# Two attention layers on eight cores: column rows copied by engines instead of DMAs, a fourth probability buffer, and later loading of layer 1's weights

## The chip, the cores and the metric

The kernel runs on the 8 cores of one Trainium2 chip. Each core computes one image of the batch, from the input to the output, and exchanges nothing with the others. The metric is the device time in microseconds (us) of the slowest core.

## The reference: what is computed

The input is 8 images of 32 x 32 positions with 192 channels, all in fp32. Two layers follow one another, each `x = x + attention(group_norm(x))`. The attention has 12 heads of 16 channels over all 1024 positions, with a relative position term added to the scores:

```python
attn = einsum('bqc,bkc->bqk', q * SCALE, k)
rel_h = einsum('bhwc,hkc->bhwk', r_q, Rh)      # Rh, Rw: rows of a table, chosen by the distance of query and key
rel_w = einsum('bhwc,wkc->bhwk', r_q, Rw)
attn = softmax(attn + rel_h[..., :, None] + rel_w[..., None, :])
out = (attn @ v) @ proj_w + proj_b
```

In layer 1 q, k and v also have a low-rank adapter (LoRA) of rank 4, which the kernel adds to the weights once.

## The kernel before

**The work of a core.** The 12 heads are 6 pairs, numbered 0 to 5. A score unit is one head's product of 128 keys with 1024 queries; a step is the two units of a pair for the same 128 keys, so a pair has 8 steps and a layer 48. For a step TensorE makes the scores (L566, four products of 512 columns), ScalarE their exponential into a ring of `P_RING = 3` probability buffers (L727), and TensorE the values with the sums (L576): four products, each with 32 stationary columns and 512 moving ones, into four groups of 32 PSUM partitions. Scores run up to `LEAD = 4` units ahead. An fp32 product stands in the trace as two weight loads and two MATMUL records.

**Relative positions inside the product.** The operand `q[i]` (two buffers, one for even and one for odd pairs) holds 128 rows: q and its remainder, 64 rows of the column term (32 high and 32 low ones, `COLUMNS` to `AGAIN`), and 16 rows of the row term. `k[i]` holds k and one-hot rows. There are four variants of `q[i]`, for the four blocks of key rows; they differ in the 16 last rows only, and DVE copies rows 0 to 112 from variant 0 to variants 1 to 3 (`spread`, L839, three casts; TensorE waits for each before the steps that read it).

**Stage before the pairs.** After normalisation and the q and k products (L513) come 16 units of relative products (L548), 8 for the row term and then 8 for the column term (w). A w unit has 4 lines; a line is one product with 128 stationary columns (32 offsets x 4 heads) and 96 moving ones. ScalarE rounds each unit into a high part (L702), DVE makes the low part (L821); `rel_lo` counts the latter. Then TensorE makes four units of v (L559, banks taken in turn) and DVE adds the bias (L832, `v_taken`).

**How operands reach q and k.** Output partitions are ordered with the head in the lowest place, so that a pair's rows lie two partitions apart, and only a DMA can gather them. For pairs 0 and 1, SyncE (SP) issues copies within SBUF: q (L401), k (L408), the row term of pair 0 (L416), and, once `rel_lo` is 16, the column term by `place_columns` (L390): three DMAs on SP, one on ScalarE's queue. The row term of pair 1 comes from DRAM. For pairs 2 to 5 all rows come from DRAM: GpSimd (POOL) stores the row term (L466, 3 x 1 MB, waited for as `h_stored`), the column term (L471, 2 x 1 MB, after pair 0's operands have landed), q (L474) and k (L475, 1 MB each), in this order on one queue; SP loads pair p+1 (`place_stored`, eight DMAs) when all scores of pair p-1 are made (`s_done`).

```python
    sp.wait_ge(S.rel_lo, REL_UNITS)
    place_columns(sp, t, S, 0, (0,))
    place_columns(sp, t, S, 1, (0, 1))
    place_rows(1, 1)
```

**Layer 1's weights.** POOL issues their six loads (L319 to L325) when variant 3 of pair 0 is spread. TensorE makes the three adapter products (L338) ahead of steps 4, 5 and 6 of pair 1; the first waits for the loads. DVE adds them, scales and splits the weights and sets the tables (L350 to L379) in pair 1, ahead of the spread for pair 2.

## Time and profile before

| what | us |
|---|---|
| median of 3 runs (lowest, highest) | 330.23 (327.23, 330.58) |
| the profiled execution | 329.37 |
| its span, slowest core (core 7) | 327.6 |
| spans of the 8 cores | 317.7 to 327.6 |
| busy on core 7: TensorE, ScalarE, DVE, POOL | 296.9, 230.8, 175.4, 35.4 |
| mean granted TensorE clock of core 7 | 0.969 |

The profile is one execution; its page and the rows below are of core 7 unless a row says otherwise. The span runs from a core's first to its last instruction, and the device time is 1.8 us longer here. PE is TensorE's matmul side, PEld its weight loads, ACT ScalarE, SPq, POOLq and ACTq the queues' own instructions.

### The profile page before, as it was taken

The numbers are of one execution on the slowest core, as the hardware profiler recorded it, in microseconds if no ns is written. First come the engines' busy times: TensorE is split into PE (matmuls) and PEld (weight loads), VectorE is DVE, ScalarE is ACT, GpSimd is POOL, SyncE is SP. The second block draws the span as 40 slices with busy tenths as digits, with TensorE's granted clock in tenths as the row PEclk, the third lists the DMA queues.
The fourth block names the chain that finished last, engine by engine and source line by source line (L and its number), as shares of the span: only waits on it lengthen the run. The fifth ranks groups of instructions, "written<-read, shape, count | busy, mean of one in ns | idle before, by whom it ended". The sixth has DMA issues, their size and how long they took to land.

```text
span 327.6 us, 4349 instructions; the slowest of 8 cores (317.7 to 327.6 us)
## 1 busy us (share of the span) xinstructions
PE 296.9 (91%) x1665; PEld 159.2 (49%) x1665; DVE 175.4 (54%) x333; ACT 230.8 (70%) x273; POOL 35.4 (11%) x45
## 2 busy tenths in 40 slices
PE   2599967997999998999999999399999999999992
PEld 1489964442444442444338899234434444444320
DVE  2699644064177644745178976404637373837070
ACT  1178525898369998999617954289989999999911
POOL 5307206200000000000000550310000000000000
PEclk9999997999599999999999999789999999999997
DMA  7409897998167395800000699895949394920003
GB/s 170 82 6 147 192 356 221 269 229 194 39 103 122 67 140 101 130 17 1 0 3 0 102 126 374 233 318 215 147 72 160 64 167 55 166 57 2 0 0 104
DMA packets 12635, 40.52 MB, mean 124 GB/s; under 512 B 2664, under 2 KB 3544, under 8 KB 11584
## 3 DMA queue, kind: packets, MB, share of 16 engines
q1 hardware_dynamic: 9216, 24.14, 41.3%
q0 software_dynamic: 3120, 15.44, 14.3%
q10 hardware_dynamic: 272, 0.60, 0.7%
q8 instruction: 14, 0.23, 0.3%
q14 instruction: 13, 0.11, 0.1%
HBM read 18.41 MB, written 15.47 MB: 103 GB/s over the span
## 4 chain that ended last, share of the span: by engine, by line
PE 64%; DMA 23%; DVE 5%; SPq 3%; POOL 2%; issue 1%; ACT 1%; POOLq 0%
PE scores L566 23%; PE acc L576 20%; DMA k<-scratch_k 7%; DMA lora_b<-in_L_lora_b 7%; PE scores L548 7%; PE scores L513 6%; DMA q<-split 6%; DMA v_bias<-in_L_v_bias 3%; PE scores L484 2%; PE acc L548 2%; PE scores L583 2%; DVE late L864 1%; PE acc L583 1%; PE acc L338 1%; SPq L408 1%
## 5 line engine op out<-in xcount | busy, mean ns | idle before, releaser
L727 ACT ACTIVATE probs_ring<-scores 128x1024 f32<-128x1024 f32 x192 | 180.6, 1034 | 42.4 <-PE scores L566 42.2
L566 PE MATMUL scores<-q,k 128*128 128x512 f32 x384 | 113.6, 428 | 12.2 <-DMA q<-split 10.3
L566 PEld LDWEIGHTS scores<-q,k 128*128 128x128 f32 x384 | 68.4, 195 | 86.4 <-ACT probs_ring L727 38.4
L576 PE MATMUL acc<-probs_ring,v 128*32 128x512 f32 x768 | 99.0, 610 | 0.0
L839 DVE CAST q<-q 112x2048 fp32r<-112x2048 f32 x36 | 42.0, 1223 | 65.2 <-DMA k<-scratch_k 38.5
L576 PEld LDWEIGHTS acc<-probs_ring,v 128*32 128x32 f32 x768 | 17.5, 109 | 41.2 <-issue 27.6
L864 DVE TENSOR_TENSOR late<-acc,inverses 32x512 f32<-32x512 f32 (+1 forms) x48 | 33.0, 687 | 1.5
L845 DVE STREAM_TRANSPOSE turned<-acc 128x512 f32<-128x512 f32 x12 | 8.6, 716 | 36.8 <-PE acc L576 36.8
L462 POOL CAST q<-q_both 128x512 fp32r<-128x512 f32 x12 | 12.2, 1063 | 139.4 <-DVE q_both L815 139.4
L513 PE MATMUL scores<-split 96*128 96x512 f32 x72 | 18.9, 423 | 0.0
L513 PEld LDWEIGHTS scores<-split 96*128 96x128 f32 x72 | 14.6, 205 | 3.6 <-DVE split L804 0.4
L484 PE MATMUL scores<-averages 96*96 96x192 f32 x48 | 12.2, 411 | 4.2 <-DMA averages<-in_averages 4.2
L852 DVE RECIPROCAL recips<-turned 32x16 f32<-32x16 f32 x48 | 11.8, 245 | 1.5
L484 PEld LDWEIGHTS scores<-averages 96*96 96x96 f32 x48 | 9.3, 207 | 5.5 <-DMA averages<-in_averages 4.2
L737 ACT ACTIVATE x<-acc 96x512 f32<-96x512 f32 x2 | 1.2, 594 | 14.6 <-DVE stats L1078 7.8
L548 PE MATMUL scores<-q,table_w 128*128 128x96 f32 x96 | 11.0, 275 | 0.0
L548 PE MATMUL scores<-q_both,table_h 128*128 128x96 f32 x96 | 11.0, 275 | 0.0
L548 PEld LDWEIGHTS scores<-q,table_w 128*128 128x128 f32 x96 | 10.9, 192 | 0.0
L548 PEld LDWEIGHTS scores<-q_both,table_h 128*128 128x128 f32 x96 | 10.9, 192 | 0.0
L583 PE MATMUL scores<-late,proj_w 128*96 128x512 f32 (+1 forms) x24 | 10.4, 616 | 0.0
L697 ACT ACTIVATE q_both<-scores,qk_bias 64x512 fp32r<-64x512 f32 x12 | 8.2, 685 | 2.6 <-PE scores L513 2.4
L685 ACT ACTIVATE std<-acc,eps 96x2 f32<-96x2 f32 x2 | 0.5, 260 | 13.5 <-PE acc L497 13.5
(91 smaller groups left out, 213.0 us busy)
## 6 DMA issues: line engine op xcount, KB each, us to landing
scratch_h<-probs_ring POOLq DMA_DIRECT2D x6, 1024.0 KB, 10.3
q<-scratch_h SPq DMA_DIRECT2D x20, 256.0 KB
scratch_w<-split POOLq DMA_DIRECT2D x4, 1024.0 KB, 9.6
q<-scratch_w SPq DMA_DIRECT2D x8, 512.0 KB
k<-scratch_k SPq DMA_DIRECT2D x24, 128.0 KB
scratch_q<-q_both POOLq DMA_DIRECT2D x2, 1024.0 KB, 15.6
scratch_k<-late POOLq DMA_DIRECT2D x2, 1024.0 KB, 16.9
q<-scratch_q SPq DMA_DIRECT2D x8, 256.0 KB
```

Of the source, the lines that this page charges most:

```text
L462: nc.gpsimd.tensor_copy(turned, lines).then_inc(S.q_turned, 1)
L484: nc.tensor.matmul(t.banks[NC2 * NHALF - 1][0:CH, 0:2 * CH], t.averages[:, 0, :], t.averages[:].rearrange("p a c -> p (a c)"), start=True, ...
L513: last = nc.tensor.matmul(t.banks[u], (t.w_hi, t.w_lo)[w_part][:, c, bass.ts(tile, 128)], (t.x_hi, t.x_lo)[x_part][:, c, half(n)], start=( ...
L548: last = nc.tensor.matmul(dst, table, window(is_w, line), start=(i == 0), stop=(i == REL_LINES - 1), skip_group_check=True)
L566: last = nc.tensor.matmul(dst[:, half(n)], t.k[p % 2][:, e, bass.ts(s, 128)], t.q[p % 2][:, e, s // COLBLOCKS, half(n)], start=True, stop= ...
L576: last = nc.tensor.matmul(t.acc[p % 2][head_block(n, e), :], t.v[:, 2 * p + e, s, :], probs[:, e, half(n)], start=(s == 0), stop=(s == KTI ...
L583: return nc.tensor.matmul(dst, proj_w[rows, c, CH * oc:CH * (oc + 1)], t.heads[rows, c, queries], start=start, stop=stop)
L727: nc.scalar.activation(t.probs[n % P_RING][:, e, :], score_buffer(t, m)[:], ACT.Exp, bias=-SHIFT).then_inc(S.exp_done, 1)
L839: nc.vector.tensor_copy(t.q[p % 2][0:MAIN, :, v, :], t.q[p % 2][0:MAIN, :, 0, :].bitcast(F32)).then_inc(S.spread, 1)
L845: nc.vector.transpose(t.turned[:], acc[:]).then_inc(S.sums_turned, 1)
L852: nc.vector.reciprocal(t.recips[block, :], sums).then_inc(S.inverted, 1)
L864: nc.vector.tensor_tensor(t.heads[first:first + rows, chunk, half(n)], acc[block, :], t.inverses[block, :], ALU.mult).then_inc(S.behind_se ...
```

## The change

- The w table is laid out head by head. A line of a w unit is now four products, one for each head, with 32 stationary columns and 96 moving ones, into PSUM partitions 0, 32, 64 and 96 on. So a head's 32 offsets lie on 32 neighbouring partitions.
- The four column DMAs of pairs 0 and 1 are gone. ScalarE copies pair 0's high part and DVE its low part, each in two halves (after w units 4 and 8), two copies a half. DVE makes pair 1's four copies after pair 0's spread. TensorE and `spread` wait for `w_placed`. The count of operand DMAs for pairs 0 and 1 falls from 9 to 7.
- POOL stores the w rows as soon as `rel_lo` is 16, no longer after pair 0's operands.
- v units 0 to 3 use the two accumulator banks. Units 0 and 1 come before the first scores, unit 2 after two score units, unit 3 after three. Variant 1 of pair 0 is spread after v unit 1. The wait for all of v stands ahead of the first values.
- The ring has four probability buffers; the third to be used shares its memory with `x_whole`, and waits for the v products instead of `h_stored`.
- Layer 1's weights are loaded after pair 2's operands have landed; the adapter products come ahead of steps 3, 4 and 5 of pair 3, and DVE's work on the weights in pair 3 behind the spread for pair 4.
- The copies of q and k for pair 1 are issued where they were issued before.

```diff
-P_RING = 3
+P_RING = 4
+V_BANKS = (6, 7, 6, 7)
+HALF_W = (3 * REL_UNITS // 4, REL_UNITS)
+ADAPTED = 3
@@ operand_loads
-    return sum(9 if m < 2 else 8 for m in range(p % 2, p + 1, 2))
+    return sum(7 if m < 2 else 8 for m in range(p % 2, p + 1, 2))
@@ Tiles
-        self.x_whole = sb("x_whole", [CH, NC2, N])
+        self.x_or_probs = sb("x_or_probs", [128, NC2, N])
-        self.table_w = sb("table_w", [128, SPAN, HEADS4])
+        self.table_w = sb("table_w", [128, HEADS4, SPAN])
-        self.probs = [self.probs_ring[:, P_RING - 1 - i] for i in range(P_RING)]
+        self.probs = [self.probs_ring[:, 2], self.probs_ring[:, 1], self.x_or_probs[:], self.probs_ring[:, 0]]
@@
-def place_columns(eng, t, S, p, parts):
...
+def columns_of(t, p, e, part):
+
+    at, source = COLUMNS + SIDE * part, SIDE * (EACH * (p % 2) + e)
+    return t.q[p][at:at + SIDE, e, 0, :], t.w_parts[part][source:source + SIDE, 0, :].bitcast(F32)
+
+
+def half_columns(t, g, e, part):
+
+    return (a.rearrange("p (v g n) -> p v g n", v=VARIANTS, g=COLBLOCKS)[:, :, g] for a in columns_of(t, 0, e, part))
@@ sync_layer
-    place_columns(sp, t, S, 0, (0,))
-    place_columns(sp, t, S, 1, (0, 1))
@@ pool_layer
     pool.wait_ge(S.rel_lo, REL_UNITS)
-    pool.wait_ge(S.operands[0], 16 * operand_loads(0))
@@ tensor_layer
             if is_w:
-                table = t.table_w[:, SIDE - 1 - line:2 * SIDE - 1 - line].rearrange("p o h -> p (o h)")
-                dst = bank[:, bass.ts(i, LINE)].rearrange("p (u n) -> p u n", u=QUADS)
+                for h in range(HEADS4):
+                    table = t.table_w[:, h, SIDE - 1 - line:2 * SIDE - 1 - line]
+                    dst = bank[bass.ts(h, SIDE), bass.ts(i, LINE)].rearrange("p (u n) -> p u n", u=QUADS)
+                    last = nc.tensor.matmul(dst, table, window(is_w, line),
+                                            start=(i == 0), stop=(i == REL_LINES - 1), skip_group_check=True)
...
+    for u in range(V_UNITS // 2):
+        value_products(u)
+    pe.wait_ge(S.rel_lo, REL_UNITS)
+    pe.wait_ge(S.w_placed, 2 * EACH * COLBLOCKS)
...
-    begun = ahead(0, LEAD)
+    begun = ahead(0, 2)
+    value_products(2)
+    begun = ahead(begun, 1)
+    value_products(3)
+    begun = ahead(begun, LEAD - begun)
+    pe.wait_ge(G.late_loaded, LATE_LOADS)
     for n in range(STEPS):
         p, s = divmod(n, KTILES)
+        if n == 0:
+            pe.wait_ge(S.v_taken, V_UNITS)
@@ scalar_layer
-    act.wait_ge(S.rel_lo, REL_UNITS)
-    place_columns(act, t, S, 0, (1,))
+        if u + 1 in HALF_W:
+            act.wait_ge(S.rel_hi, u + 1)
+            for e in range(EACH):
+                dst, src = half_columns(t, HALF_W.index(u + 1), e, 0)
+                nc.scalar.activation(dst, src, ACT.Copy).then_inc(S.w_placed, 1)
...
+            elif n == 2:
+                act.wait_ge(S.v_done, V_UNITS)
             else:
-                act.wait_ge(S.h_stored[QUADS - 1 - n], 16)
+                act.wait_ge(S.h_stored[(2, 1, None, 0)[n]], 16)
@@ vector_layer
+        if u + 1 in HALF_W:
+            dve.wait_ge(S.rel_lo, u + 1)
+            for e in range(EACH):
+                dst, src = half_columns(t, HALF_W.index(u + 1), e, 1)
+                nc.vector.tensor_copy(dst, src).then_inc(S.w_placed, 1)
...
+        if u == 1:
+            spread(0, (1,))
...
-    spread(0)
+    spread(0, range(2, VARIANTS))
+    for part in range(2):
+        for e in range(EACH):
+            dst, src = columns_of(t, 1, e, part)
+            nc.vector.tensor_copy(dst, src).then_inc(S.w_placed, 1)
...
-        elif p == 1:
-            if "weights" in hooks:
-                dve.wait_ge(S.w_stored, 32)
-                hooks["weights"]()
+        elif p == ADAPTED and "adapters" in hooks:
+            hooks["adapters"]()
...
         if p + 1 < PAIRS:
-            spread(p + 1)
+            spread(p + 1, range(1, VARIANTS))
+        if p == ADAPTED and "weights" in hooks:
+            dve.wait_ge(S.w_stored, 32)
+            hooks["weights"]()
         normalise(p)
@@ pool_program
-        pool.wait_ge(S[0].spread, VARIANTS - 1)
+        pool.wait_ge(S[0].v_taken, V_UNITS)
+        pool.wait_ge(S[0].operands[0], 16 * operand_loads(2))
         load_weights(pool, t, io[1], W[1])
@@ tensor hooks
-        hooks = {(1, 4): lambda: adapters(0), (1, 5): lambda: adapters(1), (1, 6): lambda: adapters(2), (2, 0): adapters_taken}
+        hooks = {(ADAPTED, 3): lambda: adapters(0), (ADAPTED, 4): lambda: adapters(1), (ADAPTED, 5): lambda: adapters(2),
+                 (ADAPTED + 1, 0): adapters_taken}
```

## Rows read from the trace of the kernel before

**Rows 1.** The page: the span, and the engines' busy time
```profile
span 327.6 us, 4349 instructions; the slowest of 8 cores (317.7 to 327.6 us)
...
PE 296.9 (91%) x1665; PEld 159.2 (49%) x1665; DVE 175.4 (54%) x333; ACT 230.8 (70%) x273; POOL 35.4 (11%) x45
```

**Rows 2.** The chain that ended last: start us, us, what
```profile
42.31 9.13 DMA q<-split
...
58.05 23.65 DMA lora_b<-in_L_lora_b
...
200.76 9.03 DMA q<-split
```

**Rows 3.** Timeline: TensorE around layer 0's first scores, and at the first adapter product
```profile
43.63 2.76 PE L559 MATMUL scores<-w,x_whole 96*128 96x192 f32 x16
...
51.58 3.43 PE L566 MATMUL scores<-q,k 128*128 128x512 f32 x8 [5.18 <-DMA q<-split]
...
81.83 1.56 PE L338 MATMUL acc<-lora_b,lora_a 4*96 4x192 f32 x4 [1.94 <-DMA lora_b<-in_L_lora_b]
```

**Rows 4.** Windows: engines' busy us (instructions), granted clock, DMA share, GB/s
```profile
51.60:54.90 3.30, 3.30 (x8) 2.36 (x8) 3.30 (x3) 2.03 (x3) 2.91 (x3) 0.56 0.56 215
...
81.80:88.60 6.80, 6.77 (x20) 3.49 (x21) 0.62 (x2) 2.10 (x3) 0.00 (x0) 0.50 0.15 50
```

**Rows 5.** Timeline: w products, and value products in four column groups
```profile
35.64 5.52 PE L548 MATMUL scores<-q,table_w 128*128 128x96 f32 x48
...
62.24 0.16 PEld L576 LDWEIGHTS acc<-probs_ring,v 128*32 128x32 f32 x8 [0.36 <-issue]
62.24 1.92 PE L576 MATMUL acc<-probs_ring,v 128*32 128x512 f32 x16
```

**Rows 6.** TensorE's own semaphore instructions by source line, 81.6 to 82.0 us
```profile
L334 PEldq EVENT_SEMAPHORE  x1: 51/51/51, 81.7 to 81.7; - x1
...
L635 PEldq EVENT_SEMAPHORE  x1: 51/51/51, 81.9 to 81.9; - x1
```

**Rows 7.** Tiles split and q: min/median/max ns, first and last start
```profile
L702 ACT ACTIVATE split<-scores x12: 492/492/492, 36.7 to 199.6; 128x384 fp32r<-128x384 f32 x12
...
L839 DVE CAST q<-q x36: 1216/1222/1229, 51.5 to 294.5; 112x2048 fp32r<-112x2048 f32 x36
```

**Rows 8.** Timeline: DVE's v units 0 and 1, first values, first scores of pair 1
```profile
43.02 1.57 DVE L832 TENSOR_TENSOR v<-acc,v_bias 128x96 f32<-128x96 f32 x8 [0.73 <-PE acc L559]
...
54.94 1.06 PE L576 MATMUL acc<-probs_ring,v 128*32 128x512 f32 x8
...
68.99 1.76 PE L566 MATMUL scores<-q,k 128*128 128x512 f32 x6
```

**Rows 9.** The chain: an adapter product at full clock, and a late spread
```profile
91.34 0.83 PE acc L338 x4
...
95.97 1.15 DVE q L839
```

**Rows 10.** Timeline: stores and loads of the row term, layers 0 and 1
```profile
35.45 2.14 POOL L466 DMA_DIRECT2D scratch_h<-probs_ring  x3 [3.60 <-DVE probs_ring L821]
...
52.38 16.40 SPq L416 DMA_DIRECT2D q<-scratch_h  x4
...
65.67 3.50 DVE L839 CAST q<-q 112x2048 fp32r<-112x2048 f32 x3 [10.62 <-DMA q<-scratch_h]
...
221.01 3.50 DVE L839 CAST q<-q 112x2048 fp32r<-112x2048 f32 x3 [7.46 <-DMA q<-scratch_h]
```

**Rows 11.** Windows: the stretch of the stores and column DMAs, columns as in rows 4
```profile
36.00:52.00 16.00, 10.81 (x80) 10.55 (x79) 7.40 (x25) 4.77 (x9) 1.60 (x4) 0.97 0.94 295
```

**Rows 12.** Timeline of layer 1: SP's loads, and DVE when pair 2's operands land
```profile
210.73 17.32 SPq L416 DMA_DIRECT2D q<-scratch_h  x4
...
243.09 1.23 DVE L839 CAST q<-q 112x2048 fp32r<-112x2048 f32 x1 [6.58 <-DMA k<-scratch_k]
```

**Rows 13.** Steady stretch of layer 1: windows, columns as in rows 4
```profile
243.00:259.40 16.40, 16.29 (x96) 6.90 (x96) 8.91 (x16) 14.77 (x17) 0.00 (x0) 1.00 0.67 112
```

More of the change, by code:

```diff
@@ L378, in set_tables @@
         nc.vector.tensor_tensor(t.table_h[:, :, e], rows, head.broadcast_to((128, HSPAN, VARIANTS, HALVES)), ALU.mult)
[L379 to L380 removed]
+    head = t.own_head[:].rearrange("p (e g) -> p g e", g=HALVES).unsqueeze(3)
+    rows = t.table_rows[:, 1, :].unsqueeze(1).unsqueeze(1)
+    last = nc.vector.tensor_tensor(t.table_w[:].rearrange("p (g e) o -> p g e o", g=HALVES), rows.broadcast_to((128, HALVES, EACH, SPAN)),
+                                   head.broadcast_to((128, HALVES, EACH, SPAN)), ALU.mult)
     last.then_inc(W.table_set, 1)
[L386 to L391 removed]
+def columns_of(t, p, e, part):
[3 more added lines that the diff above has]
+    return (a.rearrange("p (v g n) -> p v g n", v=VARIANTS, g=COLBLOCKS)[:, :, g] for a in columns_of(t, 0, e, part))
 def sync_layer(nc, sp, t, S, G, scratch, exact):
@@ L547, in tensor_layer, with value_products @@
                 dst = bank.rearrange("p (u g r c) -> p u g r c", u=QUADS, g=COLBLOCKS, r=REL_LINES)[:, :, :, i]
-            last = nc.tensor.matmul(dst, table, window(is_w, line),
-                                    start=(i == 0), stop=(i == REL_LINES - 1), skip_group_check=True)
+                last = nc.tensor.matmul(dst, table, window(is_w, line),
+                                        start=(i == 0), stop=(i == REL_LINES - 1), skip_group_check=True)
         last.then_inc(S.rel_done, 1)
-    for u in range(V_UNITS):
-        unit = QK_UNITS + REL_UNITS + u
-        pe.wait_ge(S.rel_lo, REL_UNITS + u - 7)
+    def value_products(u):
+        if u < V_UNITS // 2:
+            pe.wait_ge(S.rel_lo, REL_UNITS - len(t.banks) + u + 1)
+        else:
+            pe.wait_ge(S.v_taken, u - V_UNITS // 2 + 1)
         pe.wait_ge(S.x_whole, NC2)
@@ L558, in tensor_layer @@
             for c in range(NC2):
[L559 removed]
+                last = nc.tensor.matmul(t.banks[V_BANKS[u]][:, C * s:C * (s + 1)], t.x_whole[:, c, bass.ts(2 * u + s, 128)],
                                         t.w[:, c, 2 * C:3 * C], start=(c == 0), stop=(c == NC2 - 1))
         last.then_inc(S.v_done, 1)
[L562 removed]
     def score_unit(p, e, s, dst, stop):
@@ L821, in vector_layer, with spread @@
         nc.vector.tensor_tensor(low, src, high.bitcast(F32), ALU.subtract).then_inc(S.rel_lo, 1)
+        if u + 1 in HALF_W:
[3 more added lines that the diff above has]
+                nc.vector.tensor_copy(dst, src).then_inc(S.w_placed, 1)
+    def spread(p, variants):
+        dve.wait_ge(S.operands[p % 2], 16 * operand_loads(p))
+        if p < 2:
+            dve.wait_ge(S.w_placed, 2 * EACH * COLBLOCKS + 2 * EACH * p)
+        for v in variants:
+            nc.vector.tensor_copy(t.q[p % 2][0:MAIN, :, v, :], t.q[p % 2][0:MAIN, :, 0, :].bitcast(F32)).then_inc(S.spread, 1)
     dve.wait_ge(G.ones_set, 2)
     for u in range(V_UNITS):
-        bank = t.banks[(QK_UNITS + REL_UNITS + u) % len(t.banks)]
+        bank = t.banks[V_BANKS[u]]
         dve.wait_ge(S.v_done, u + 1)
@@ L833, in vector_layer @@
         last.then_inc(S.v_taken, 1)
-    def spread(p):
-        dve.wait_ge(S.operands[p % 2], 16 * operand_loads(p))
-        for v in range(1, VARIANTS):
-            nc.vector.tensor_copy(t.q[p % 2][0:MAIN, :, v, :], t.q[p % 2][0:MAIN, :, 0, :].bitcast(F32)).then_inc(S.spread, 1)
+        if u == 1:
+            spread(0, (1,))
     def normalise(p):
```

37 lines of the change are left out of this document (17 added, 20 removed).

## The prediction

> **What bounds the kernel now.** The page gives TensorE busy 296.9 of 327.6 us [rows 1]: it works nearly all the time, so time is won only where it stands, runs slowly, or does less. In the steady stretch one pair takes it 16.4 us of which 16.29 are busy, while ScalarE has 14.77 us of work and the DMAs 67% of the stretch [rows 13]. Nothing in the change touches the 16.4 us, and a fourth probability buffer cannot shorten a loop that TensorE sets. So I went on to the chain, read for pieces that are not TensorE's [rows 2]: 9.13 us of the column DMAs in layer 0 and 9.03 us in layer 1, and 23.65 us for an adapter load. The timeline shows the first: TensorE ends its v products at 43.63 + 2.76 = 46.39 us and stands until 51.58, released by `q<-split` [rows 3]. The windows show what follows a pause: the granted clock is 0.50 to 0.56, the lower of the two levels, 1.2 GHz [rows 4]. In layer 0 the stretch from 51.60 costs 3.3 us for 8 score products; layer 1 has the same picture, shifted by 200.76 - 42.31 = 158.45 us [rows 2].
>
> **The w stage.** Before, 48 w records take 5.52 us, 0.112 us each to the start of the next, and a unit of 8 takes 0.89 us [rows 5]. After, a unit has 32 records of a quarter of the width. The nearest rows are the value products, the same fp32 records with 32 stationary columns into four column groups: 16 records of 512 columns take 1.92 us, which is four rounds of 0.43 (four records side by side), and 8 weight loads start within 0.16 us [rows 5]. So 96 columns are 0.08 us a round, with starting four records some 0.09, and a unit has 8 rounds: 0.70 us. Bounds: 0.65 us (0.08 us a round, nothing lost), which DVE and ScalarE would then come near to setting, and 32 x 0.112 = 3.6 us if short records did not overlap. I take 0.70, 1.5 us less per layer, since the four-group rows show the very form; 0.89 (nothing gained) stays in the range.
> Can TensorE's sequencer feed 32 loads and 32 products in 0.70 us, 11 ns each? One place shows it: a semaphore instruction at 81.7 (L334) and the next one at 81.9 (L635) [rows 6]; in the program 4 adapter records and 8 value records, each with a weight load, lie between them. 24 instructions in at most 0.3 - 0.05 us are 10 ns each or less.
> The Trainium skill, "TensorE: Matmul & The Clock Gate", section "Wait — 56ns, not 53.3ns?", has a rule that speaks against the change: with hardware decoding off the sequencer spends about 62 ns on each MATMUL. By it a unit would take 32 x 0.062 = 1.98 us and the two layers 20 us more than I count. Rows 6 disagree with it here, since 12 such records would have needed 0.74 us; its condition does not hold in this trace.
>
> **The column rows.** In each layer four DMAs go and 12 copies of 32 partitions come: 4 on ScalarE and 4 on DVE for pair 0 (512 elements each), 4 on DVE for pair 1 (1024). ScalarE's: 492 ns for 384 elements, so between 0.49 and 0.66 us, taken 0.6; DVE's: 1222 ns for 2048, so 0.31 for 512, with a fixed part 0.35 (up to 0.6) [rows 7]. The two after w unit 4 push ScalarE 1.2 us behind; it then does a unit in 0.55 us where TensorE needs 0.70 and is nearly even at the end. From w's start, 33.8: TensorE is through at 39.4; ScalarE's unit 8 ends about 40.8 and its last two copies at 42.0; DVE's the same. Meanwhile v units 0 and 1, each 1.35 us (16 records in 2.76 [rows 3]), keep TensorE until 42.1. The first scores start at 42.1 instead of 51.58. ScalarE's load of the exponential's table, hidden under the DMA wait today, now lies behind its copies; the first values, below, are 5 us behind the first scores and hide it.
> v units 2 and 3 (2.7 us) now come between the scores, and the first values wait for all of v. DVE: units 0 and 1 1.57 us [rows 8], variant 1 of pair 0 1.2 us [rows 7], units 2 and 3 2 x 0.8, to about 47.2. First values: 47.2 instead of 54.94 [rows 8], **7.7 us** sooner. The same sum in layer 1 gives 8.0 (there the clock stays low longer before), and the rest of its slow stretch 0.3 more: **8.3 us**. Pair 1's column copies are 4 x 0.6 us on DVE before its first normalisation; DVE waits 10.62 us there now [rows 10], so nothing is late. The copies of pair 1's q and k do not move at all: 0.
>
> **Layer 1's weights.** The first adapter product waits 1.94 us [rows 3], the end of the 23.65 us load [rows 2], and brings a stretch of 6.8 us at clock 0.50, in which TensorE, busy 6.77, does 3.4 us' worth of work [rows 4]. After, the loads lie two pairs ahead of their use: 1.9 + 3.4 = 5.3 us go. The products themselves stay, 0.83 us each at full clock [rows 9]. The spread for pair 2 starts at 95.97 behind DVE's work on the weights, and its first cast stands on the chain for 1.15 us [rows 9], of which I count 0.6 as gained (0 to 1.15); the work now lies behind the spread for pair 4, where only the normalisation follows, needed a whole pair later. **5.9 us** together. Other cores have their low clock elsewhere and no wait for the adapter, but the longest are only 3 us behind core 7, so the new longest core should be near the same sum.
>
> **What is late next: the DMAs.** All the cover above is DMA time. The stores of the row term are issued from 35.45 us and SP gets past `h_stored` only at 52.38 [rows 10]; the DMAs are 94% busy at 295 GB/s between [rows 11]. Without the 1.05 MB of column DMAs that is 3.6 us sooner, 48.8. Pair 1's row term then took 13.3 us in layer 0 (52.38 to 65.67) and 10.3 in layer 1 (210.73 to 221.01) [rows 10, 12]: 59 to 62. TensorE wants it at 68.99 - 7.7 = 61.3 [rows 8]. Wait: 0 to 2.5, taken 0.5. The w, q and k stores (4.2 MB) now follow without a pause; with pair 1's 0.5 MB they take 16 us at 295 GB/s [rows 11] and end at about 65, where pair 2's loads start at 59.7 (pair 0's scores all made, 7.7 us sooner than 67.4, the end of SP's wait inside the 16.40 us of rows 10). In layer 1 before, pair 2's loads needed 243.09 - 226.7 = 16.4 us (SP's fourth `q<-scratch_h` is over at 228.05 and the two take 1.4) [rows 12], exactly one pair's time, so each us of overlap with stores is a us of waiting: 0 to 3, taken 1.1 in each layer. Pair 3's loads in layer 0 share the DMAs with layer 1's weights (0.7 MB in small pieces): 0 to 3, taken 1.5. Sum: **+4.2 us** (0.5 to 11, the upper end if pair 1 in layer 1 waits as well). The fourth buffer's part: the third step's probabilities no longer need the last row store, which at 48.8 would be about 1 us late; counted in the above as no wait.
>
> **Sum** against the profiled execution: 327.6 - 7.7 - 8.3 - 5.9 + 4.2 = 309.9 us of span, and 329.37 - 327.6 = 1.8 around it: 311.7, say **312 us**. The profiled execution lies 0.9 us under the median of the runs shown, which changes nothing in it.
>
> **Rivals.**
> (a) The DMAs become the bound of the first three pairs: pair 1's row term waits behind the stores, which now stand ahead of it, until these end (about 65), 4 us late in each layer, and pair 2 follows late. For it: DMA share 0.94 before the pairs even start, and stores queued earlier. Against: today the same stores are issued in the same microseconds as those loads, and the loads still land in 10.3 us. Price: +4 per layer over my sum: 320 us. Chance 0.19.
> (b) The w stage gains nothing: a unit stays at 0.89 us and the first scores start at 43.7, 1.6 us later in each layer: 315. For it: ScalarE and DVE need 0.5 to 0.6 us a unit as it is, and now the copies too. I count it to the forecast's own range.
> (c) The other side, slower: the short products in four groups do not overlap, or are fed too slowly. Place: w units, 16 in the two layers. Price: 16 x (u - 0.70) us for a unit of u; from u = 0.70 + 18/16 = 1.8 us, 57 ns a record, the whole gain is gone, and at 3.6 the time is 312 + 46 = 358 us. For it: no row shows 32 different weight loads in so short a time, and a 62 ns record lands just there, at 332. Against: rows 5 and 6. Chance 0.04 for slower, 0.02 for about equal.
> (d) The change doesn't do what it says: pair 1's q and k copies are where they were, and the later load of the weights may only move the wait into pair 3, if pair 2's operands land late, and the low clock with it. Then 5.3 us of the gain are lost: 317. Against: loads issued about 77 and used about 98, and the 23.65 us were spent behind 4 MB of stores. Chance 0.07.
> Forecast (306 to 317): 0.68.
>
> **Numbers.** About 1% is what a measurement of this kernel can tell from no change. Faster by over 1% (under 327): forecast, (a), (d): 0.94; within: 0.02; slower: 0.04. The range runs from 306 (waits 0.5 instead of 4.2 and a little more from the low clock) to 320 (b with half of a, or a): it leaves out 0.2, most of it above.
>
> **What would show it.** In the profile after: no wait for `q<-split`; a w unit of about 0.7 us and TensorE going from v products to scores without a pause at about 42 us, clock 1.00 throughout from there; first values near 47; pair 1's first scores near 61; no wait at L338; waits for `q<-scratch_h` and `k<-scratch_k` of 1 to 2 us in pairs 1 to 3. Wrong would be: a w unit above 1 us, a pause over 3 us at pair 1 or 2, or a low clock inside the pairs. Then the steps on the w stage, on the DMAs, or on the clock have failed, in this order.

## The result, and the profile after

The changed kernel takes 342.11 us (median of 4 runs, 340.78 to 342.71), the kernel before 330.38 us beside it (4 runs). The ratio is 1.039, with a 95% interval of 1.035 to 1.043: **slower by 3.9%**. I had predicted 312 us, with 306 to 320 as the range. The sign was wrong too. In some executions the cores of one die run several per cent longer at a lower clock; such executions are left out of the ratios below, though not out of the medians.

The page of the changed kernel first, its span and engines, to be read beside [rows 1]:

```profile
span 340.9 us, 5141 instructions; the slowest of 8 cores (330.9 to 340.9 us)
...
PE 295.6 (87%) x2049; PEld 157.0 (46%) x2049; DVE 184.3 (54%) x349; ACT 236.0 (69%) x281; POOL 34.6 (10%) x45
```

TensorE is busy 1.3 us less than before and the span is 13.3 us longer: in sum, the loss is standing time. The list of waits says on what (engine, line, what it waited for; us in total, times, longest):

```profile
DVE q L862 <- DMA q<-scratch_h: 36.5, 2, 18.3
...
PE scores L577 <- DMA q<-scratch_h: 22.0, 2, 11.1
...
PE scores L577 <- DMA q<-probs_ring: 4.8, 2, 2.6
```

Two waits of 11 us, one a layer, for `q<-scratch_h`: pair 1's row term. Two of 2.4 us on average for `q<-probs_ring`: pair 0's. The chain has the first as two pieces:

```profile
51.56 25.11 DMA q<-scratch_h
...
123.30 0.82 PE acc L343 x4
...
214.43 23.74 DMA q<-scratch_h
```

Two loads that took 13.3 and 10.3 us before [rows 10, 12] take 25.1 and 23.7. The adapter products (L343) have no wait in front of them. The timeline of layer 0, all engines, puts the pieces in order:

```profile
34.10 1.53 PE L553 MATMUL acc<-q,table_w 128*32 128x96 f32 x64
...
35.32 1.37 SPq L426 DMA_DIRECT2D q<-probs_ring  x2
...
35.45 3.48 PE L553 MATMUL scores<-q,table_w 128*32 128x96 f32 x159
...
39.28 0.93 PE L553 MATMUL scores<-q,table_w 128*32 128x96 f32 x33 [0.35 <-issue]
...
40.14 2.87 PE L571 MATMUL acc<-w,x_or_probs 96*128 96x192 f32 x16
...
41.63 1.56 POOL L478 DMA_DIRECT2D scratch_w<-split  x2 [3.89 <-DVE split L849]
...
45.22 2.04 PE L577 MATMUL scores<-q,k 128*128 128x512 f32 x4 [2.21 <-DMA q<-probs_ring]
...
50.84 17.92 SPq L426 DMA_DIRECT2D q<-scratch_h  x4
...
53.32 1.07 PE L587 MATMUL acc<-probs_ring,v 128*32 128x512 f32 x8 [0.42 <-issue]
...
76.71 1.22 PE L577 MATMUL scores<-q,k 128*128 128x512 f32 x2 [10.93 <-DMA q<-scratch_h]
```

The w stage lasts from 34.10 to 40.14 and pair 0's first scores start at 45.22. TensorE has pair 0's last scores made at 65.8, and pair 1's start at 76.71. The windows show what the DMAs did meanwhile (columns as in [rows 4]; the last three numbers are granted clock, DMA share and GB/s):

```profile
41.00:46.00 5.00, 2.79 (x15) 2.43 (x14) 3.56 (x12) 2.51 (x4) 2.68 (x4) 0.86 1.01 356
46.00:52.00 6.00, 6.00 (x20) 5.52 (x20) 1.08 (x5) 2.96 (x3) 0.00 (x0) 0.54 1.05 308
52.00:76.70 24.70, 13.36 (x77) 5.64 (x75) 5.78 (x11) 12.30 (x13) 0.00 (x0) 0.83 0.48 148
...
76.70:82.50 5.80, 5.79 (x20) 2.60 (x24) 3.49 (x3) 2.54 (x3) 0.00 (x0) 0.53 0.44 147
```

Here is the surprise. Until 52 us the DMAs are full, at 308 to 356 GB/s. Then, with stores still under way and, from 65.8, TensorE waiting for a load, they fall to less than half: share 0.48, 148 GB/s. A load that is late behind a crowd would be late on full DMAs. On this core the pause before pair 0 is followed by a stretch at 0.54 of the clock and the one at pair 1 by 0.53, close to the lower of the two levels, 1.2 GHz. Not every pause is: cores 0, 2, 3, 5 and 6 paused 1.5 to 2.2 us before pair 0 and then ran at 1.00 from 46 to 52 us, and so did core 4 itself after its pause of 2.6 us in layer 1. Core 0's window:

```profile
46.00:52.00 6.00, 5.58 (x33) 3.44 (x35) 4.54 (x12) 3.85 (x5) 0.00 (x0) 1.00 1.02 264
```

What is slow is the storing of the w rows, two stores of 1 MB a layer. The view of the tile `scratch_w`, of before and then of after (us from the issue to the landing, smallest, median and largest of the kernel's four stores of the w rows):

```profile
DMA to landing us min/median/max: 6.3/9.6/16.1
```

```profile
DMA to landing us min/median/max: 6.0/19.7/35.1
```

The two stores of a layer raise one semaphore, and the view takes its 16th step for the first landing and its 32nd for the second. So only the later one says that the rows are stored: 35.1 us after the issue in layer 0 and 32.9 in layer 1, where it was 16.1 and 11.6 before. The minimum and the median mix in the earlier count.

The page's table of queues for POOL's queue (packets, MB, share of 16 engines), after, has 4656 packets, where before it and x1 below have 3120 for the same bytes (in the trace the additional ones are of 4 bytes each):

```profile
q0 software_dynamic: 4656, 15.44, 14.9%
```

**Theory A**, formed from these rows. The change has also reordered the scratch copy of the w rows, in lines that the diff ahead of the prediction leaves out:

```diff
-scratch["w"][...].rearrange("o e g u n -> (o e g) u n")
+scratch["w"][...].rearrange("o g e u n -> (g e) o (u n)")
-"w": dram("w", [2 * SIDE, EACH, HALVES, QUADS - 1, N])
+"w": dram("w", [2 * SIDE, HALVES, EACH, QUADS - 1, N])
```

The store now writes the pattern `(g e) o (u n)`, whose slowest dimension has 4 entries (two halves by two heads); before it was `(o e g)`, 128 entries. By the theory a store with a slowest dimension of 4 is dealt to 4 of the 16 DMA engines. These stay busy with it for up to 35 us, and pair 1's loads, which use all 16, finish only when their shares on the busy engines have. No view shows the single DMA engines, so this had to be tried.
The Trainium skill, "DMA: Bandwidth & Descriptors", section "Why a DMA increments its semaphore by 16 and not by 1", has the rule: the number of engines is the largest k up to 16 that divides the size of the slowest dimension (of size above 1) of both patterns. For 128 entries against 4 that gives k = 4; for the store of before, 16. The landing times above agree with it.

The trace's semaphore events fit the theory more closely. The q store, which follows the w stores on POOL's queue, raises its semaphore in two halves: on the eight cores eight steps come between 47.5 and 51.8 us and the other eight between 64.1 and 81.6. In x1 (its longest core) all sixteen come between 58.8 and 64.8. If each step stands for one of the 16 DMA engines, which the trace does not tell, half of the engines were held up, four for each of the two w stores; the DMA share of 0.48 fits that.

A table of where layer 0 and layer 1 stood, from the timelines of the longest core of each kernel: when pair 0's first scores start, and then the time from one pair's first scores to the next one's. x1 and x9 are experiments below.

```
us               before    after      x1       x9
L0 pair 0 at      51.6      45.2     46.4     43.8
L0 pair 0 to 1    15.8      31.5     21.7     19.0
L0 pair 1 to 2    23.3      18.9     16.4     18.1
L0 pair 2 to 5    51.9      52.5     55.3     51.6
to L1 pair 0      67.3      61.5     62.4     61.1
L1 pair 0 to 1    16.6      28.6     20.9     19.0
L1 pair 1 to 2    16.6      18.4     17.9     17.0
L1 pair 2 to 5    49.1      49.4     49.2     53.5
to the end        35.4      34.9     35.0     34.8
sum              327.6     340.9    325.2    317.9
```

After against before: the two starts of a layer give 6.4 and 5.8 us and the step from pair 1 to 2 in layer 0 gives 4.4; the steps from pair 0 to pair 1 cost 15.7 and 12.0, the rest 2.2 together. In these two, v units 2 and 3, which now stand between pair 0's scores, are 4.7 us (at the lower clock) and 2.9, and the waits 10.9 and 11.1. In layer 1 that is 2.0 us more than the step costs: there the kernel before ran this step's first products at the lower clock and the changed kernel does not.

### The profile page after: what moved, and what is told of

It reads as the page before. It is cut to its first block, busy times and chain, and to the rows that moved or that the text cites. A ratio compares the mean times of both kernels' runs of the same rounds, so it can differ in the third digit from the quotient of the medians.

```text
span 340.9 us, 5141 instructions; the slowest of 8 cores (330.9 to 340.9 us)
## 1 busy us (share of the span) xinstructions
PE 295.6 (87%) x2049; PEld 157.0 (46%) x2049; DVE 184.3 (54%) x349; ACT 236.0 (69%) x281; POOL 34.6 (10%) x45
## 3 DMA queue, kind: packets, MB, share of 16 engines
q1 hardware_dynamic: 8736, 22.57, 35.1%
q0 software_dynamic: 4656, 15.44, 14.9%
## 4 chain that ended last, share of the span: by engine, by line
PE 62%; DMA 28%; DVE 3%; SPq 3%; POOL 1%; issue 1%; ACT 1%
PE scores L577 24%; PE acc L587 22%; DMA q<-scratch_h 14%; DMA scratch_h<-probs_ring 8%; PE scores L520 5%; DMA k<-scratch_k 3%; PE scores L558 3%; DMA v_bias<-in_L_v_bias 2%; PE scores L491 2%; PE scores L594 2%; DVE late L901 1%; PE acc L594 1%; PE acc L558 1%; POOL scratch_h L474 1%; PE acc L343 1%
## 5 line engine op out<-in xcount | busy, mean ns | idle before, releaser
L755 ACT ACTIVATE probs_ring<-scores 128x1024 f32<-128x1024 f32 x144 | 137.4, 1035 | 37.9 <-PE scores L577 37.9
L577 PE MATMUL scores<-q,k 128*128 128x512 f32 x384 | 115.0, 429 | 27.6 <-DMA q<-scratch_h 22.0
L587 PE MATMUL acc<-probs_ring,v 128*32 128x512 f32 x576 | 72.3, 600 | 0.8 <-issue 0.8
L755 ACT ACTIVATE x_or_probs<-scores 128x1024 f32<-128x1024 f32 x48 | 46.5, 1022 | 19.5 <-PE scores L577 19.5
L587 PEld LDWEIGHTS acc<-probs_ring,v 128*32 128x32 f32 x576 | 13.7, 108 | 32.3 <-issue 28.5
L587 PE MATMUL acc<-x_or_probs,v 128*32 128x512 f32 x192 | 27.3, 643 | 0.0
L520 PEld LDWEIGHTS scores<-split 96*128 96x128 f32 x72 | 14.8, 207 | 3.7 <-DVE split L832 0.4
L571 PE MATMUL acc<-w,x_or_probs 96*128 96x192 f32 x64 | 13.4, 364 | 0.0
L571 PEld LDWEIGHTS acc<-w,x_or_probs 96*128 96x128 f32 x64 | 12.4, 217 | 0.9
L558 PEld LDWEIGHTS scores<-q_both,table_h 128*128 128x128 f32 x96 | 10.9, 192 | 0.0
```

What stands on the lines that cost most here:

```text
L520: last = nc.tensor.matmul(t.banks[u], (t.w_hi, t.w_lo)[w_part][:, c, bass.ts(tile, 128)], (t.x_hi, t.x_lo)[x_part][:, c, half(n)], start=( ...
L558: last = nc.tensor.matmul(dst, table, window(is_w, line), start=(i == 0), stop=(i == REL_LINES - 1), skip_group_check=True)
L571: last = nc.tensor.matmul(t.banks[V_BANKS[u]][:, C * s:C * (s + 1)], t.x_whole[:, c, bass.ts(2 * u + s, 128)], t.w[:, c, 2 * C:3 * C], sta ...
L577: last = nc.tensor.matmul(dst[:, half(n)], t.k[p % 2][:, e, bass.ts(s, 128)], t.q[p % 2][:, e, s // COLBLOCKS, half(n)], start=True, stop= ...
L587: last = nc.tensor.matmul(t.acc[p % 2][head_block(n, e), :], t.v[:, 2 * p + e, s, :], probs[:, e, half(n)], start=(s == 0), stop=(s == KTI ...
L755: nc.scalar.activation(t.probs[n % P_RING][:, e, :], score_buffer(t, m)[:], ACT.Exp, bias=-SHIFT).then_inc(S.exp_done, 1)
```

## Experiments

Ratios are to the kernel before on the same chip, with 95% intervals; experiments on different chips are compared by their ratios. x1 to x4 shared one chip (before: 328.24 us), x5 to x8 a second (328.57), x9 to x12 a third (328.97).

**x1_rows16: the same order of entries, with a slowest dimension of 128.** The scratch tensor is laid out so that `g`, `e` and `o` lie side by side and merge.

```diff
-"w": dram("w", [2 * SIDE, HALVES, EACH, QUADS - 1, N])
+"w": dram("w", [2, HALVES, EACH, SIDE, QUADS - 1, N])
-pool.dma_start(scratch["w"][SIDE * part:SIDE * (part + 1)].rearrange("o g e u n -> (g e) o (u n)"),
+pool.dma_start(scratch["w"][part].rearrange("g e o u n -> (g e o) (u n)"),
```

A pair's load of its w rows becomes two DMAs for one.

> The changed kernel with another layout of the stored w rows: the store's slowest dimension has 128 entries instead of 4, and pair p+1's w rows are loaded by two DMAs instead of one. Theory A (the store lies on only 4 of the 16 DMA engines, and what shares those engines waits): each half of the store lands about 10 us after its issue, not 20; the wait of 11 us for pair 1's row term goes to 0 to 2 us in both layers, the low-clock stretches of 13.7 us with it; DMA share over 0.8 from 52 to 65 us; time 312 to 320 us. Theory B (any store issued before pair 1's row load delays it, wherever it lies): the wait stays at 8 us or more and the time at 335 us or more.

Measured 326.59 us, ratio 0.9957 (0.9927 to 0.9987). The store lands in a median of 14.4 us, with no stragglers (view of the tile), and POOL's queue has a third fewer packets:

```profile
DMA to landing us min/median/max: 11.8/14.4/18.3
```

```profile
q0 software_dynamic: 3120, 15.44, 15.0%
```

The windows from 52 to 64 us, after and then x1, show the same work on TensorE and twice the traffic:

```profile
52.00:64.00 12.00, 11.58 (x67) 5.18 (x65) 5.77 (x10) 9.24 (x10) 0.00 (x0) 1.00 0.52 131
```

```profile
52.00:64.00 12.00, 11.59 (x68) 5.62 (x68) 5.76 (x10) 9.52 (x10) 0.00 (x0) 0.97 0.93 263
```

By the ratios (1.039 and 0.9957) this one pattern was worth 4.3%, some 14 us, and the loss is explained. The gain is not yet there: theory A had said 312 to 320, and 0 to 2 us for the wait at pair 1, which is 1.2 to 5.2 us in layer 0 over the eight cores. Pair 1's row load still takes 14 us, and pair 0's is late (timeline of x1's TensorE):

```profile
46.42 2.05 PE L580 MATMUL scores<-q,k 128*128 128x512 f32 x4 [2.78 <-DMA q<-probs_ring]
...
68.13 0.72 PE L580 MATMUL scores<-q,k 128*128 128x512 f32 x2 [1.18 <-DMA q<-scratch_h]
```

**x6_heads: 16 engines in another way.** The changed kernel with its own scratch layout and loads; each store is cut in four of 32 rows, so that the slowest dimension is 32.

```diff
-pool.dma_start(scratch["w"][SIDE * part:SIDE * (part + 1)].rearrange("o g e u n -> (g e) o (u n)"), ...)
+for h in range(HEADS4):
+    g, e = divmod(h, EACH)
+    pool.dma_start(scratch["w"][SIDE * part:SIDE * (part + 1), g, e].rearrange("o u n -> o (u n)"), ...)
```

> The changed kernel, scratch layout and loads as they are, but each half of the w store cut into four DMAs, one for a head, each with 32 rows as slowest dimension. Theory A (4 of 16 engines): like x1_rows16, 324 to 329 us, pair 1's wait 1 to 5 us; POOL issues 6 DMAs more, 4 us. Rival D (what made x1_rows16 faster was its other layout in DRAM or its two loads): no gain, 340 us or more.

Measured 329.1 us, ratio 1.0015 (0.9984 to 1.0047), at the upper end of theory A's 324 to 329. The addresses written and the loads are those of the changed kernel; only the patterns of the store differ. That rejects the rival by which the places in the scratch copy were at fault.

**x2_store_late: the rival that the store's time of issue is at fault.** The w store used to wait for pair 0's operands and now goes at once (41.6 us, 52.0 before). Here it waits until pair 1's operands have landed.

```diff
+pool.wait_ge(S.operands[1], 16 * operand_loads(1))
 for part in range(2):
     pool.dma_start(scratch["w"][SIDE * part: ...
```

> The changed kernel with its own store pattern, but the w rows are stored only when pair 1's operands have landed. Theory A: pair 1 no longer waits for its row term (0 to 2 us), but the store still needs 20 us and more, so that it ends about 85 us and pair 2 waits 5 to 12 us instead, at its w rows; 330 to 342 us. Theory B (only the order matters): pair 1 waits no longer and pair 2 at most 2 us; 312 to 320 us.

Measured 353.26 us, ratio 1.0772 (1.0713 to 1.0830), well above both numbers. Pair 1 no longer waits and pair 2 does, for more:

```profile
96.48 1.22 PE L578 MATMUL scores<-q,k 128*128 128x512 f32 x2 [14.79 <-DMA k<-scratch_k]
```

The stores are slow here too, 25.0 us until both have landed. Theory A's direction is kept, its size here was too small.

**x3_rows16_late: x1 with the same late store.**

> Both: the other layout, and the store after pair 1's operands. Theory A: no more than 1 to 2 us away from x1_rows16 in either direction, as the store on all engines takes about 10 us wherever it starts, with some wait at pair 2 (q and k stores then end near 75 us). Theory B: faster than x1_rows16 by 10 us or more.

Measured 335.53 us, ratio 1.0267 (1.0188 to 1.0345): neither number. Theory A had wanted at most 2 us against x1, and it is 9 us slower. With 16 engines the wait at pair 2 is 8.6 us for 14.8, but it is there:

```profile
89.93 1.22 PE L581 MATMUL scores<-q,k 128*128 128x512 f32 x2 [8.59 <-DMA k<-scratch_k]
```

So holding the stores back costs time even on 16 engines: the q and k stores stand behind them on the same queue, and all 4 MB have to be away before pair 2's loads.

**x4_before_early: the kernel before, with the early w store alone.**

```diff
 pool.wait_ge(S.rel_lo, REL_UNITS)
-pool.wait_ge(S.operands[0], 16 * operand_loads(0))
```

> The kernel before, with only its w store moved to where the change has it (as soon as the last w unit is split, not after pair 0's operands). Its store has 128 rows as slowest dimension. Theory A: within 1% of the kernel before (the column DMAs may land 1 to 3 us later, as the stores share all engines with them). Theory B: slower by 5 us or more in each layer, as pair 1's row term comes 10 us late.

Measured 330.23 us, ratio 1.0060 (1.0022 to 1.0098): the early issue with the 128-row pattern costs 0.6%, some 2 us, within theory A's 1%. It does not account for a loss of 3.9%.

**x5_direct: x1, with pair 1's row term out of the queue behind the stores.** It is copied from the tile in which it was made (as pair 0's is), instead of waiting for the store to the scratch copy and loading from there; the store of its quad goes, since nobody reads it any more. ScalarE's fourth step, which overwrites the tile, waits for the copy.

```diff
-source = (scratch["h"][...] if p else t.h_parts[part][0:128:HALVES, 0, :])
+source = (scratch["h"][...] if p > 1 else t.h_parts[part][p:128:HALVES, 0, :])
-for u in range(QUADS - 1, -1, -1):
+for u in range(QUADS - 1, 0, -1):
     pool.dma_start(scratch["h"][u]...)
```

> x1_rows16, and pair 1's row term is copied from the SBUF rows themselves as soon as the last w unit is split; the first third of the row-term store (1 MB) is left out, as nothing reads it then, and the fourth ring buffer waits for that copy. Theory A (in x1_rows16 the rest of the wait at pair 1, 1 to 5 us, is the load standing behind 3 MB of row stores and beside 4 MB of others): pair 1 waits for nothing, its first scores come 17.4 us after pair 0's (19.6 to 22.5 in x1_rows16), 4 to 8 us faster than x1_rows16 in all: 318 to 323 us. Theory C (the DMAs' total work binds, whoever goes first): the wait moves to pair 2, and the time is within 2 us of x1_rows16.

Measured 323.34 us, ratio 0.9824 (0.9757 to 0.9890), just above what A expected (318 to 323), and faster than both kernels. The wait at pair 1 is gone. What is left is at pair 0 (1.5 to 2.5 us) and, on some cores, at pairs 2, 3 and 5; it is longest at pair 3 on core 6:

```profile
100.10 1.22 PE L580 MATMUL scores<-q,k 128*128 128x512 f32 x2 [4.82 <-DMA k<-scratch_k]
```

**x7_weights_early: x1 with layer 1's weights loaded and used as before.**

```diff
-pool.wait_ge(S[0].v_taken, V_UNITS)
-pool.wait_ge(S[0].operands[0], 16 * operand_loads(2))
+pool.wait_ge(S[0].spread, VARIANTS - 1)
 load_weights(pool, t, io[1], W[1])
...
-hooks = {(ADAPTED, 3): ..., (ADAPTED, 4): ..., (ADAPTED, 5): ..., (ADAPTED + 1, 0): adapters_taken}
+hooks = {(1, 4): ..., (1, 5): ..., (1, 6): ..., (2, 0): adapters_taken}
```

> x1_rows16 with layer 1's weights loaded and used where the kernel before does it (loads after pair 0's spread, adapter products in pair 1, DVE's work ahead of the spread for pair 2). By my prediction's step: 3 to 6 us slower than x1_rows16, with a wait of some us at the first adapter product on some cores and 0.6 us before pair 2's spread. Rival: no difference beyond 1 us, since only one core of eight had that wait in the kernel before and the pauses at pair 1 have given the loads their time.

Measured 328.56 us, ratio 1.0001 (0.9971 to 1.0031). Against x1, on another chip, the later loading looks worth 0.4%, with intervals that overlap; even their far ends differ by 1.0%, 3.4 us, so it is not the 5.9 us of my sum. On core 7 pair 1 waits 7 us; the weights now load beside its rows:

```profile
68.51 1.22 PE L580 MATMUL scores<-q,k 128*128 128x512 f32 x2 [7.08 <-DMA q<-scratch_h]
```

This kernel has all of the change but the moved weights, with the store mended, and stands exactly where the kernel before stands. What is gained at the start of a layer is lost again, mostly at pair 1: TensorE waits there 2.9 to 9.1 us in layer 0 and up to 3.2 in layer 1.

**x8_direct_rows_first: x5, with the row-term stores held until pair 0's operands have landed.**

```diff
 pool.wait_ge(S.rel_lo, REL_UNITS // 2)
+pool.wait_ge(S.operands[0], 16 * operand_loads(0))
 for u in range(QUADS - 1, 0, -1):
```

> x5_direct, and POOL issues the row-term stores only when pair 0's operands have landed. Theory A: pair 0's row term lands before the v units 0 and 1 are made, the pause of 2 to 2.8 us before the first scores and the low clock after it go, 2 to 5 us a run faster than x5_direct. Rival: ScalarE's first exponential then waits for the first store instead, and the time is that of x5_direct or up to 3 us more.

Measured 330.35 us, ratio 1.0072 (1.0038 to 1.0106), 2.5% above x5's ratio. Pair 0's scores wait 0.6 us at most, where they waited 1.8 to 2.5 in x5, and then ScalarE stands: its first probabilities go to a tile that is still being stored (ScalarE's timeline).

```profile
50.53 1.94 ACT L762 ACTIVATE probs_ring<-scores 128x1024 f32<-128x1024 f32 x2 [8.34 <-DMA scratch_h<-probs_ring]
```

**x9_direct_weights_early: x5 with the weights as before** (the edit of x7).

> The kernel with the direct copy of pair 1's row term (x5), with layer 1's weights loaded and used as in the kernel before (loads once pair 0 is spread, adapters in pair 1). It prices the later loading where no wait at pair 1 hides it. Against the same kernel with the weights as before but pair 1's rows through the scratch copy the price was 2.0 us. Theory A (the prediction's step, 1.9 us of wait and 3.4 us of low clock, and 0.6 for the cast, is whole once the wait at pair 1 is gone): 5 to 6 us slower than x5, 328 to 330 us, and a wait for lora_b of about 2 us in pair 1 or 2. Theory B (the wait for lora_b belonged to the old order of the stores and is gone with it; the low clock of the two versions lies at other pauses): 0 to 2.5 us slower than x5, 323 to 326 us, no wait for lora_b over 0.5 us.

Measured 318.85 us (317.80 to 322.07), ratio 0.9716 (0.9621 to 0.9811): the fastest kernel of the study, and neither theory's number. I had expected 0 to 6 us on top of x5; it came out 3.6 us below it (0.9716 against 0.9824, intervals that overlap a little). POOL issues the weights' loads at 53 us, and TensorE comes to the adapter products at 75 without a wait. First POOL's timeline, then TensorE's:

```profile
53.02 0.67 POOL L324 DMA_DIRECT2D w<-in_L_qkv_w  x1 [10.14 <-DVE q L868]
```

```profile
62.27 1.20 PE L580 MATMUL scores<-q,k 128*128 128x512 f32 x4
...
75.16 0.89 PE L343 MATMUL acc<-lora_b,lora_a 4*96 4x192 f32 x4
```

At 62.27 the first two of the four score products are pair 0's and the last two, from about 62.8, pair 1's: no pause between the pairs. Set beside x7 (1.0001), which differs from it in pair 1's rows alone, those rows, with the 1 MB store that falls away with them, were worth 2.85%, 9.4 us. One price of the early weights is seen too: DVE does its work on them ahead of the spread for pair 2, and TensorE stands 0.55 us for it in the middle of pair 2, on nearly every core.

**x10_direct_ring3: x5 with three probability buffers.**

```diff
-P_RING = 4
+P_RING = 3
-self.probs = [ring[:, 2], ring[:, 1], self.x_or_probs[:], ring[:, 0]]
+self.probs = [ring[:, 2], ring[:, 1], ring[:, 0]]
```

> x5 with three probability buffers instead of four: step 2 of layer 0 and 1 then writes the buffer from which pair 1's row term is copied, and waits for that copy to land. Theory A (the prediction's: TensorE sets the loop, the fourth buffer is worth nothing in the pairs; only the first steps count): within 0.5% of x5, 322 to 325 us, with a wait of ScalarE of 0 to 2 us at step 2 of each layer. Theory B (the fourth buffer lets ScalarE run ahead over TensorE's pauses and takes waits out of the pairs): 327 us or more, the pair's period longer than 16.4 us.

Measured 326.77 us, ratio 0.9907 (0.9864 to 0.9951), 0.8% above x5, with intervals that overlap: between the two. The pair's period is still 16.3 us where nothing waits, so the fourth buffer does nothing inside the pairs, as A says. What the trace shows is a wait of ScalarE at step 2 of pair 0, on most cores longer than A's 0 to 2 us (longest in layer 1 of core 5). It is the wait for the direct copy of pair 1's rows, from the buffer that the third step now writes:

```profile
214.30 4.69 ACT L759 ACTIVATE probs_ring<-scores 128x1024 f32<-128x1024 f32 x5 [4.04 <-DMA q<-probs_ring]
```

**x11_direct_rows_between: x5 with the second row-term store after pair 0's operands.**

> x5 with the second of its two row-term stores (quad 1) issued only once pair 0's operands have landed; the first goes at once, since ScalarE's first exponential needs its buffer. In x5 pair 0's row term takes 9 to 10 us to land and TensorE waits 1.8 to 2.5 us for it, on some cores with 3.4 to 6.8 us of low clock behind it. Theory A (the row term shares the DMAs with 2 MB of stores; with 1 MB it lands 2 to 3 us sooner): the wait falls under 0.8 us, 2 to 4 us less per execution, 319 to 322 us, if the second store lands before ScalarE's second step (about 52 us). Theory B (the stores and loads only change places; ScalarE's second exponential now waits for the second store as the first one did for the first): a pause of 2 to 5 us some 4 us behind the first scores, 325 to 330 us.

Measured 326.62 us, ratio 0.9950 (0.9908 to 0.9993), theory B: ScalarE's second step waits as the first did in x8 (core 0).

```profile
54.18 1.94 ACT L763 ACTIVATE probs_ring<-scores 128x1024 f32<-128x1024 f32 x2 [3.94 <-DMA scratch_h<-probs_ring]
```

And on the same core pair 0's wait did not shrink; it is 4.4 us, and 2.1 us or more on each of the others. Why half of the stores in front made nothing land sooner stays open.

```profile
47.01 2.04 PE L582 MATMUL scores<-q,k 128*128 128x512 f32 x4 [4.37 <-DMA q<-probs_ring]
```

**x12_direct_weights_later: x5 with the weights loaded still later**, after pair 3's operands, and the adapters in steps 5 to 7.

> x5 with layer 1's weights loaded once pair 3's operands have landed (about 95 us, not 77) and the adapter products in pair 3's steps 5 to 7 instead of 3 to 5. In x5 pair 3's first scores wait 1.9 to 4.8 us for k<-scratch_k, with the weights' loads issued in the same microsecond. Theory A (the two share the DMAs, and the weights' small pieces are what makes pair 3 late): the wait at pair 3 is gone, 2 to 5 us less, 318 to 321 us, and nothing new at pair 4 since DMAs are 67% busy there. Theory B (pair 3's loads are late because pairs' loads take a whole pair's time in any case, or the weights only make pair 4 late instead): within 0.5% of x5, 322 to 325 us, with the wait at pair 3 or 4.

Measured 321.48 us, ratio 0.9792 (0.9713 to 0.9871), which can't be told from x5. Pair 3's wait is gone on all cores but one (0.56 us) and has come back at pair 4, up to 2.5 us (TensorE, core 0):

```profile
111.55 0.86 PE L343 MATMUL acc<-lora_b,lora_a 4*96 4x192 f32 x4 [0.38 <-DMA lora_b<-in_L_lora_b]
...
116.61 1.22 PE L580 MATMUL scores<-q,k 128*128 128x512 f32 x2 [2.54 <-DMA k<-scratch_k]
```

On six of the eight cores TensorE now also waits for `lora_b`, up to 1.5 us, and on three it waits 1.1 to 2.1 us at pair 2, which this edit does not touch. The wait that moved is theory B's: the weights make late whichever pair's loads they run beside. In x9 pair 2's loads come 10 us behind them (issued at 63), and are in time.

## Why the prediction was wrong, step by step

**The step that failed first: "the DMAs", where the stores were counted by their bytes.** I wrote that the w, q and k stores "now follow without a pause" and take 16 us at 295 GB/s, and priced all DMA waits at 4.2 us, 11 at most. The diff also changed the destination pattern of the w store, and I gave that line no price at all. With a slowest dimension of 4 the DMAs moved 131 to 148 GB/s after 52 us instead of some 260, the two stores took up to 35 us, and TensorE waited 11 us for pair 1 in each layer (on the eight cores 8.5 to 13.5 in layer 0, 5.2 to 11.1 in layer 1). Mending the pattern alone gives some 14 us back (x1), and x6 shows that it is the pattern and not the place. My rival (a) had the right place, pair 1 behind the stores, but took full DMAs for granted and so came to 4 us a layer.

**The second: that pair 1's row term would wait 0.5 us.** This was a term of the same sum. SP was to pass `h_stored` at 48.8 and the load to take 10 to 13 us. SP passed it at 50.84 here and at 53.2 in x1. Over the eight cores that is 47.4 to 50.8 in the changed kernel and 50.0 to 52.5 before: 2 us sooner instead of 3.6. The likely reason, not tried alone, is that the 1.05 MB of column DMAs that I took out of the stretch were replaced by 2 MB of w stores moved into it. The load then takes 14 to 19 us in layer 0 (x1, x7), also on 16 engines, and 12 to 15 in layer 1. TensorE waited 1.2 to 5.2 us for it in layer 0 of x1 and 3 to 9 in x7. It is this that eats most of the gain: x7 is level with the kernel before, and x9, with pair 1's rows copied directly, is 2.8% below it.

**Pair 0's start at 42.1, first values at 47.2.** Measured 45.22 and 53.32. The copies were through at 42.05 (ScalarE) and 42.23 (DVE), nearly as summed, and v unit 1 at 43.0, 0.9 late, mostly by the w stage's start and its pause. But I had taken pair 0's row term, issued at 35.3, as landed. It lands at 45.1: 9.8 us beside 3 MB of stores. Before, the column rows came later than it and hid it. The pause is 2.2 us, and on this core the stretch after it runs at 0.54 of the clock, so that 1.6 us are left of the 7.7. Core 4 is the worst case: the median over the eight cores is 54.0 before and 49.4 after, 4.6 us sooner, and five cores have no low clock there. In x9 first values come at 50.56 on the longest core, with the same pause (2.1 us), and the median is 49.4 too.

**The w stage** had the right size: 0.70 us a unit was the estimate, and 159 records start in 3.48 us, 22 ns each, which is 0.70 for 32. The whole stage is 6.04 us with a pause of 0.35 us in it that no view explains. ScalarE's two copies took 1.28 us (1.2 summed), DVE's two 0.87 (0.70). Rival (c) is rejected. The Trainium skill ("TensorE: Matmul & The Clock Gate", section "Wait — 56ns, not 53.3ns?") states 62 ns a MATMUL for hardware decoding switched off; an estimate by that figure is 4.0 us for the first 64 records. They took 1.53 us, so the rule does not hold for this kernel.

**Layer 1's weights, 5.9 us**, was far over. The wait and the low clock of [rows 3, 4] are indeed gone in the changed kernel, and the step's own signs came out as said. But they are gone as well with the weights early (x7, x9: no wait at the adapter product on any core): `lora_b` lands 7.8 us after its issue in x9, where it took 23.65 behind the later stores of before. The move looks worth 0.4% where pair 1 waits for DMAs (x1 against x7) and seems to cost about 1% where it doesn't (x5 against x9); in both the intervals overlap, so neither sign is certain. The 0.6 us for the late cast was sized right: x9 shows 0.55. What the traces do show is whose loads it meets; rival (d)'s "only move the wait into pair 3" is what x5 shows.

**The fourth buffer** I counted at nothing "as no wait". In the version with the direct copy it looks worth 0.8% (x5 against x10, whose intervals overlap), through a wait that only this version has. For the changed kernel itself it was not measured alone.

**The signs named** were the right ones to look at. "A pause over 3 us at pair 1 or 2" came true, at 10.9 us, and it stands for the step on the DMAs. "Clock 1.00 throughout from there" held up to pair 1 on five cores of eight.

The sum again, with what was measured: predicted -7.7 -8.3 -5.9 +4.2 = -17.7 us. With the store on 16 engines and no wait at pair 1 (x9, the weights not moved) the steps on the column rows and the w stage, with the fourth buffer, are worth 9.3 us (2.84%) of the 16.0; what is missing of them lies at pair 0's wait, the low clock that follows it on some cores, and at waits of up to 2.4 us in pairs 2 to 5. How the rest divides among these I can't say: the low stretches fall at other places on each core. Left untried: a way to have pair 0's row term land sooner without making ScalarE wait (both tries, x8 and x11, only moved the wait), and the early weights together with x10's three buffers.

## What to carry to other kernels

Read each DMA whose access pattern the diff touches as a new DMA, even where bytes, tensors and order of entries are the same: look at the size of its slowest dimension on both sides, and bring it to a multiple of 16 (128 in x1 and 32 in x6 mended what 4 had cost), by a layout in which dimensions merge or by splitting the DMA. A sign for the trouble here was a wait for a DMA while the DMA share stood at half. And where a cover is used up (here the column DMAs that hid pair 0's row term), list every transfer that was hidden under it, not only the one that the change removes; a transfer that can be copied from where the data was made need not queue behind a store.

## What the runs showed of the hardware

- Two stores of 1 MB, each with four entries in its slowest dimension, took up to 35.1 us until both had landed, and halved the traffic of the core (131 against 263 GB/s in the same 12 us) while another queue's load took 25.1 us. I had expected loads to pass them. The Trainium skill, "DMA: Bandwidth & Descriptors", section "Queues, rings and completion order", says that each DMA engine takes turns between its queues packet by packet; by that a load spread over 16 engines ends when its share on the busiest has. The 25.1 us of pair 1's load beside 14.1 in x1 are in that direction. But the load ended only 1 us before the stores in both layers (76.7 and 77.6, 238.2 and 239.4); no row shows one engine, and why a load of half a MB was held so long stays open.
- 32-column weight loads and products of 96 columns in four column groups start 22 ns apart over 159 records, with fp32 operands and a new weight load for each.
- On core 4 a pause of 2.2 us before pair 0 was followed by 6 us at clock 0.54, with 6.0 x (1 - 0.54) = 2.8 us lost behind it: more than the pause itself. On cores 0, 2, 3, 5 and 6 pauses of 1.5 to 2.2 us at the same place were followed by clock 1.00. So a short wait may bring a loss behind it, and here it did on three cores of eight (on 1 and 7 3.4 us at clock 0.50 to 0.51).
